# Softmax denominators of an eight-head attention: from accumulators on ScalarE and a transposed reciprocal, to a column of ones beside the values

## The chip, the cores and the metric

The kernel runs on one core of a Trainium2 chip. A core has a matrix engine (TensorE, PE in the profile), a vector engine (VectorE, DVE), a scalar engine (ScalarE, ACT), a general engine (GpSimd, POOL) and 16 DMA engines whose queue the sync engine (SP) fills. Each engine works off its own instructions in the order in which they are written, and engines wait for each other by semaphores. The metric is the device time of one execution in microseconds (us); lower is better.

## What is computed

Three layers run over 8 sequences of 374 tokens with 128 features: a gated recurrence, an attention layer with relative positions, and a mixture of 16 experts with a shared one. The change lies in the attention's softmax:

```python
B, S, D = x.shape                       # 8, 374, 128
H, hd = (NUM_HEADS, HEAD_DIM)           # 8 heads of 16
...
content = jnp.einsum('bhqd,bhkd->bhqk', q + bias_u, k)
pos_score = _rel_shift(jnp.einsum('bhqd,hpd->bhqp', q + bias_v, p))
attn = jax.nn.softmax((content + pos_score) * scale, axis=-1)
out = jnp.einsum('bhqk,bhkd->bhqd', attn, v)
out = out.transpose(0, 2, 1, 3).reshape(B, S, D) @ Wo.T + bo
```

After it come a layer norm, the choice of 4 of 16 experts for each token, and the experts.

## The kernel before

The program has three stages. The first (to about 75 us) is the recurrence. The second (to about 477 us) is the attention, a software pipeline over the 8 sequences, here called batches: while batch b is in its softmax, the projections of b+1 are made ("nxt" in the code) and the output, norm and routing of b-1 are finished ("prev"). The third is the experts' matmuls.

A batch's attention is 24 units (8 heads times 3 tiles of 128 query rows), two at a time: 12 slots, n = 0 to 11, written out for every engine in the same order (`pe_body`, `act_body`, `dve_body`). Queries and keys are 374 wide and padded to 384. In slot n:

- PE makes the content scores of the next slot's two units (`content`, L1002), two position products (`positions`, L1011), then transposes the probabilities of the slot before (`probs_transposes`, L1021) and multiplies transposed probabilities with values (`weighted_values`, L985).
- DVE adds content and position scores and takes their least (the operation at L1565; the scores are negated, so the least is the maximum), and copies transposed probabilities out of PSUM (L1579).
- ACT takes the two exponentials (`exponential`, L1272) and copies two position products out (`position_out`, L1261), which SP writes to memory and reads back shifted.

Between these stand the side jobs, listed in `side_jobs` as (slot, behind, name, index): "behind" 0 puts a job ahead of the transposes of that slot on PE, 1 behind them. All side jobs share one PSUM bank (`bank[7]`, `mi`): PE may write the next only when an engine has emptied the one before (`misc_free`). DVE's part of a job with behind 0 in slot n comes at the end of DVE's slot n, ahead of the scores of slot n+1.

The sums of the softmax are accumulated on ACT: each exponential also writes the sum of its row into `rowsum` (`accum_out`), a column for each unit. In slot 0 of the next batch DVE takes the reciprocal of all 24 columns (L1570, 128x24, `inv_ready`). Job `rt` in slot 2 transposes them (L952), DVE copies them out (`inv_T`, L1468), jobs `rb` in slots 3 and 4 spread them over the 32 rows that each head of a group of four has (L954, with the constant `head_rows`), and DVE multiplies `oT`, the transposed attention output, by what they left in PSUM (L1471). ACT copied `oT` out of PSUM, the first four heads in slot 10, the other four in slot 4 of the next batch (L1297, L1292, `oT_copied`). Job `wo` in slot 5 is the output projection (L958); DVE adds the residual (L1474) and takes the norm's statistics.

Each head's 16 value columns stand in `v_pad` at the start of 32 columns, of which the other 16 are zero.

Of the kernel before, what the change touches and what calls it, by code (L numbers as in the profile page):

```python
# [16 lines left out]
P = 128  # L17
# [3 lines left out]
NT = 3  # L21
# [160 lines left out]
def side_jobs(att, prev, nxt):  # L182

    jobs = []
    if att:
        jobs += [(1, 0, "squ", 2), (2, 1, "sk", 3), (3, 1, "squ", 3)]
    if prev:
        jobs += [(2, 0, "rt", 0), (3, 0, "rb", 0), (4, 0, "rb", 1), (5, 0, "wo", 0), (6, 1, "x2t", 0), (7, 0, "gate", 0),
                 (9, 0, "count", 0)]
# [14 lines left out]
LOOP = B - 4  # L204
DVE_PER_BATCH = 26

# [10 lines left out]
def build(nc, a, out):  # L217
    ctx = ExitStack()
    with ctx:
# [6 lines left out]
        def sem(name):  # L226
            return ctx.enter_context(nc.semaphore(name))
# [13 lines left out]
        tri = sb("tri", [P, P])  # L241
        head_rows = sb("head_rows", [NH, 2, P])
        template = sb("template", [P, 4, P])
# [72 lines left out]
        probs = sb("probs", [P, 4, TP])  # L316
        rowsum = sb("rowsum", [P, UNITS])
        inv_rowsum = sb("inv_rowsum", [P, UNITS])
        probsT = sb("probsT", [P, 2, QUAD, NT, P])
        oT = sb("oT", [P, 2, TP])  # L320
        inv_T = sb("inv_T", [NH, TP])
        h2 = sb("h2", [P, NT, D])
# [92 lines left out]
        probsT_ps, probsT_sb, av_done = sem("probsT_ps"), sem("probsT_sb"), sem("av_done")  # L415
        inv_ready, oT_copied = sem("inv_ready"), sem("oT_copied")
        x2_ready, h2_kept = sem("x2_ready"), sem("h2_kept")
# [196 lines left out]
        def _(pool):  # L614
# [3 lines left out]
            def pw(sem_, value):  # L618
# [13 lines left out]
                                     pattern=[[1, P]], channel_multiplier=-1))  # L632
            step.did(g.affine_select(out=head_rows[:, :, :], in_=ones[0:NH, :].unsqueeze(1).to_broadcast([NH, 2, P]), compare_op=ALU.is_ge,
                                     fill=0.0, base=0, pattern=[[P, 2], [1, P]], channel_multiplier=-HP))
# [6 lines left out]
            step.did(g.affine_select(out=head_rows[:, :, :], in_=head_rows[:, :, :], compare_op=ALU.is_ge, fill=0.0, base=HP - 1,  # L641
                                     pattern=[[-P, 2], [-1, P]], channel_multiplier=HP))
            for n, spread in enumerate((spread_q_hi, spread_q_lo, spread_k_hi, spread_k_lo)):
# [194 lines left out]
        def _(pe):  # L838
# [90 lines left out]
            def side(b, pos_in_list, name, j):  # L929
# [11 lines left out]
                elif name in ("sqv", "squ", "sk"):  # L941
# [6 lines left out]
                    ins = mm(mi[:, 0:TP], sl[:, j, :], lo[:, 0:TP], start=False, stop=True)  # L948
                elif name == "rt":
                    pe.wait_ge(inv_ready, b)  # L950
                    for t in range(NT):
                        ins = tr(mi[0:NH, t * P:(t + 1) * P], inv_rowsum[:, t * NH:(t + 1) * NH], ident[:])  # L952
                elif name == "rb":
                    ins = mm(mi[:, 0:TP], head_rows[:, j, :], inv_T[:, :], start=True, stop=True)  # L954
                elif name == "wo":
# [213 lines left out]
        def _(act):  # L1169
# [93 lines left out]
            def exponential(b, n, i):  # L1263

                quad, t, e, pair = duo(n)
                act.wait_ge(scored, UNITS * b + 2 * n + i + 1)
                if i == 0:
                    wait(act, probsT_ps, DUOS * b + n - 1)
                if n == 0 and i == 0:
                    wait(act, inv_ready, b)  # L1270
                col, k = t * NH + 2 * pair + i, 2 * (n % 2) + i
                f(probs[:, k, 0:T], score[n % 2][:, i, :], ACT.Exp, bias=least[:, k:k + 1], scale=-1.0,  # L1272
                  accum_out=rowsum[:, col:col + 1]).then_inc(probs_ready, 1)

# [123 lines left out]
        def _(dve):  # L1398
# [57 lines left out]
            def dve_side(b, i, name, j, part):  # L1456

                n = jobs_before(b) + i
                if name not in ("v", "rt", "rb", "wo", "gate", "count"):
                    return  # L1460
                if part == 0:
                    dve.wait_ge(misc_ps, n + 1)
                if (name, part) == ("v", 0):
                    wait(dve, v_pad_ready, b + 1)
                    v.tensor_tensor(v_rows[:, :, :], mi[:, 0:TP].rearrange("p (t d) -> p t d", t=NT),
                                    bv_row[:, :].unsqueeze(1).to_broadcast([P, NT, D]), ALU.add).then_inc(misc_free, 1)
                elif (name, part) == ("rt", 0):
                    v.tensor_copy(inv_T[:, :], mi[0:NH, 0:TP]).then_inc(misc_free, 1)  # L1468
                elif (name, part) == ("rb", 0):
                    dve.wait_ge(oT_copied, 2 * b - 1 + j)  # L1470
                    v.tensor_tensor(oT[:, j, :], oT[:, j, :], mi[:, 0:TP], ALU.mult).then_inc(misc_free, 1)  # L1471
# [75 lines left out]
            def dve_body(b, att, prev, nxt, slots=range(DUOS)):  # L1547
# [9 lines left out]
                for n in slots:  # L1557
                    quad, t, e, pair = duo(n)
                    for i in range(2 if att else 0):
                        if i == 0:  # L1560
# [6 lines left out]
                                               accum_out=least[:, k:k + 1]).then_inc(scored, 1)  # L1567
                    if n == 0 and prev:
                        dve.wait_ge(probs_ready, UNITS * b)
                        v.reciprocal(inv_rowsum[:, :], rowsum[:, :]).then_inc(inv_ready, 1)  # L1570
                    sides(2 * n)
# [208 lines left out]
```

## Time and profile before

| | us |
|---|---|
| median of 3 runs | 1401.59 (1401.44 to 1403.95) |
| profiled execution, its own time | 1401.25 |
| its span, first to last instruction | 1399.5 |

| engine | busy us, share of the span |
|---|---|
| PE | 1278.8, 91% |
| ACT | 996.8, 71% |
| DVE | 987.7, 71% |
| POOL | 660.8, 47% |

The span is what the profile's instructions cover; 1.75 us lie around it. Busy shares are an average over stages with different limits, so a change in the attention is read from the attention's part of the trace: from the order of time on each engine, with the idle time ahead of an instruction and what ended it.

### The profile page before, as it was taken

What the parts mean: (1) busy time and instruction counts of PE and PEld (TensorE: products, weight loads), DVE (VectorE), ACT (ScalarE), POOL (GpSimd) and SP (SyncE); (2) the same over time, 40 slices, a digit from 0 to 9 for tenths busy, and PEclk for the clock granted to TensorE, in tenths of its full rate; (3) what the DMA queues carried; (4) which work ended last, traced back from release to release, by engine and by line L of the source; (5) the groups of instructions that cost most, each with busy time, mean ns of one, the idle gap of its engine ahead of it and who ended that gap; (6) DMA issues with size and microseconds to landing.
All of it is one profiled execution on the core that took longest, in us unless ns stands there. A gap on an engine that the chain in (4) does not pass through costs nothing.

```text
span 1399.5 us, 26773 instructions
## 1 busy us (share of the span) xinstructions
PE 1278.8 (91%) x7585; PEld 993.8 (71%) x7585; DVE 987.7 (71%) x2255; ACT 996.8 (71%) x2012; POOL 660.8 (47%) x593
## 2 busy tenths in 40 slices
PE   6768887888888899999999999999999999999994
PEld 4435554555555587888888888888888888888873
DVE  3715677766767587677777787777777777777772
ACT  3458787778766255567777787887777877777762
POOL 5610143244325430012655566666656666666662
PEclk9958999999989599999999999999999999999997
DMA  2057777777885114413545455555545545555512
GB/s 73 12 186 260 260 266 245 265 268 252 280 288 180 47 41 131 121 56 97 130 99 129 96 145 144 140 135 136 141 125 142 142 133 137 143 144 144 142 14 55
DMA packets 180147, 208.00 MB, mean 149 GB/s; under 512 B 13553, under 2 KB 143600, under 8 KB 179952
## 3 DMA queue, kind: packets, MB, share of 16 engines
q1 hardware_dynamic: 159152, 191.98, 42.7%
q0 software_dynamic: 20928, 15.22, 7.2%
q8 instruction: 31, 0.51, 0.2%
q14 instruction: 36, 0.29, 0.1%
HBM read 135.55 MB, written 73.13 MB: 149 GB/s over the span
## 4 chain that ended last, share of the span: by engine, by line
PE 72%; ACT 8%; DVE 6%; issue 6%; POOL 4%; DMA 2%; SPq 1%; DVEq 0%; ACTq 0%; POOLq 0%
PE bank L1093 12%; PE bank L1095 12%; PE bank L1094 12%; PE bank L1112 6%; PE bank L1113 6%; PE bank L1114 6%; ACT probs L1272 3%; PE bank L1021 2%; PE bank L1011 2%; ACT pos_out L1261 2%; PE bank L985 2%; DMA pos_scores<-pos_out 1%; PE bank L947 1%; PE bank L1076 1%; PE bank L1084 1%
## 5 line engine op out<-in xcount | busy, mean ns | idle before, releaser
L1680 DVE TENSOR_TENSOR g_lo<-bank,g_hi 128x512 fp32r<-128x512 f32 (+2 forms) x415 | 281.8, 679 | 153.2 <-ACT g_hi L1344 147.3
L1344 ACT CAST g_hi<-bank 128x512 fp32r<-128x512 f32 (+2 forms) x415 | 240.3, 579 | 194.9 <-DVE bank L1724 192.6
L1724 DVE TENSOR_TENSOR bank<-act_a,bank 128x512 f32<-128x512 f32 (+2 forms) x415 | 283.3, 683 | 34.5 <-PE bank L1095 11.6
L1369 ACT ACTIVATE act_a<-bank 128x512 f32<-128x512 f32 (+2 forms) x415 | 245.5, 592 | 28.8 <-PE bank L1095 21.1
L799 POOL DMA_INDIRECT token_sums<-y_rows,row_id x124 | 194.3, 1567 | 55.1 <-issue 34.4
L1095 PE MATMUL bank<-x_hi,lo_hnT 128*128 128x512 f32 (+1 forms) x550 | 217.4, 395 | 0.0
L1112 PE MATMUL bank<-g_hi,hi 128*128 128x512 f32 (+3 forms) x495 | 175.7, 355 | 6.6 <-DVE g_lo L1680 6.5
L1113 PE MATMUL bank<-g_lo,hi 128*128 128x512 f32 (+3 forms) x495 | 175.7, 355 | 0.0
L1114 PE MATMUL bank<-g_hi,lo 128*128 128x512 f32 (+3 forms) x495 | 174.8, 353 | 0.0
L1272 ACT ACTIVATE probs<-score,least 128x374 f32<-128x374 f32 x192 | 118.5, 618 | 63.5 <-DVE least L1565 48.0
L742 POOL TENSOR_TENSOR lo<-raw,hi 128x768 fp32r<-128x768 f32 (+2 forms) x120 | 154.2, 1374 | 18.6 <-ACT hi L1252 18.6
L742 POOL TENSOR_TENSOR lo_HX<-raw,hi_k_stack 128x384 fp32r<-128x384 f32 (+1 forms) x40 | 76.0, 1911 | 173.7 <-ACT hi_k_stack L1252 173.7
L742 POOL TENSOR_TENSOR lo_hnT<-raw,hi_p_stack 128x384 fp32r<-128x384 f32 (+1 forms) x40 | 71.9, 1798 | 158.4 <-ACT hi_p_stack L1252 158.4
L1095 PE MATMUL bank<-x_hi,lo_HX 128*128 128x256 f32 (+3 forms) x440 | 133.4, 303 | 0.0
L1095 PEld LDWEIGHTS bank<-x_hi,lo_hnT 128*128 128x128 f32 (+1 forms) x550 | 102.3, 186 | 25.2
L1261 ACT COPY pos_out<-bank 128x511 f32<-128x511 f32 x192 | 106.2, 590 | 18.8 <-DMA pos_scores<-pos_out 8.5
L1579 DVE COPY probsT<-bank 128x384 f32<-128x384 f32 x192 | 97.2, 548 | 27.7 <-PE bank L1021 15.3
L1093 PE MATMUL bank<-x_hi,hi_qv_stack 128*128 128x512 f32 (+1 forms) x275 | 113.1, 411 | 1.0 <-DVE x_lo L1607 1.0
L1112 PEld LDWEIGHTS bank<-g_hi,hi 128*128 128x128 f32 (+1 forms) x495 | 93.3, 188 | 23.4 <-DVE g_lo L1680 8.7
L1094 PE MATMUL bank<-x_lo,hi_qv_stack 128*128 128x512 f32 (+1 forms) x275 | 108.8, 395 | 0.0
L1094 PE MATMUL bank<-x_lo,hi_p_stack 128*128 128x512 f32 (+1 forms) x275 | 108.7, 395 | 0.0
L1093 PE MATMUL bank<-x_hi,hi_p_stack 128*128 128x512 f32 (+1 forms) x275 | 108.6, 395 | 0.0
(255 smaller groups left out, 2694.4 us busy)
## 6 DMA issues: line engine op xcount, KB each, us to landing
raw<-in_ffn_w SPq DMA_DIRECT2D x78, 682.5 KB
pos_scores<-pos_out SPq DMA_DIRECT2D x96, 512.0 KB, 4.6
pos_in<-pos_scores SPq DMA_DIRECT2D x192, 187.0 KB, 3.9
raw<-in_ffn_w SPq DMA_DIRECT2D x39, 640.0 KB
xe<-dispatched_x SPq DMA_DIRECT2D x23, 288.0 KB, 2.8
dispatched_x<-pad_rows SPq DMA_DIRECT2D x16, 144.0 KB, 1.9
xe<-dispatched_x SPq DMA_DIRECT2D x16, 144.0 KB, 2.2
token_sums<-y_rows,row_id POOLq DMA_INDIRECT x124
```

The lines of the kernel that those rows point to most:

```text
L742: ins = g.tensor_tensor(lo[s][0:rows, part], raw[s][0:rows, part], hi[s][0:rows, part].bitcast(F32), ALU.subtract)
L799: pool.indirect_dma_start(sum_dram[:, :], bass.IndirectOffsetOnAxis(row_id[:, one.s, t:t + 1], 0), y_rows[:, one.s, t, :], None, compute_o ...
L1093: mm(dst, hi[one.ws][:, cols_], x_hi[:, one.s, 0:n], start=True, stop=False)
L1094: mm(dst, hi[one.ws][:, cols_], x_lo[:, one.s, 0:n], start=False, stop=False)
L1095: ins = mm(dst, lo[one.ws][:, cols_], x_hi[:, one.s, 0:n], start=False, stop=True)
L1112: mm(dst, wh, gh, start=k == 0, stop=False)
L1113: mm(dst, wh, gl, start=False, stop=False)
L1114: ins = mm(dst, wl, gh, start=False, stop=k == FC - 1)
L1344: nc.scalar.copy(g_hi[0:rows, buf, 0:w], bank[3 + buf][0:rows, 0:w]).then_inc(g_hi_ready, 1)
L1369: f(act_a[0:rows, buf, 0:w], bank[buf][0:rows, 0:w], ACT.Silu).then_inc(silu_ready, 1)
L1680: v.tensor_tensor(g_lo[0:rows, buf, 0:w], bank[3 + buf][0:rows, 0:w], g_hi[0:rows, buf, 0:w].bitcast(F32), ALU.subtract).then_inc(g_lo_rea ...
L1724: v.tensor_tensor(bank[3 + buf][0:rows, 0:w], act_a[0:rows, buf, 0:w], bank[3 + buf][0:rows, 0:w], ALU.mult).then_inc(product_ready, 1)
```

## The change

Column 16 of every head's 32 in `v_pad` is set to one. The product of probabilities and values then has the row sum in row 16 of each head's 32, copied out with `oT`. Job `rt`, the accumulators, `rowsum`, `inv_rowsum`, `inv_T`, the 128x24 reciprocal and their semaphore `inv_ready` go. Jobs `rb` multiply `oT` by a constant 128x128 matrix `head_sum`, which spreads row 16 over the head's 32 rows; they wait for `oT_copied` on PE. DVE takes the reciprocal of the 128x384 result in PSUM, waits for it, and multiplies.

```diff
@@ side_jobs
     if prev:
-        jobs += [(2, 0, "rt", 0), (3, 0, "rb", 0), (4, 0, "rb", 1), (5, 0, "wo", 0), ...
+        jobs += [(3, 0, "rb", 0), (4, 0, "rb", 1), (5, 0, "wo", 0), ...
...
-DVE_PER_BATCH = 26
+DVE_PER_BATCH = 28
@@ POOL, at the start
-            step.did(g.affine_select(out=head_rows[:, :, :], ...
+            step.did(g.affine_select(out=head_sum[:, :].rearrange("p (i c) -> p i c", i=QUAD),
+                                     in_=ones[:, :].rearrange("p (i c) -> p i c", i=QUAD), compare_op=ALU.is_equal, fill=0.0,
+                                     base=-HD, pattern=[[-HP, QUAD], [0, HP]], channel_multiplier=1))
+
+            step.did(g.memset(v_pad[:, :, :, HD:HD + 1], 1.0))
...
-            step.did(g.affine_select(out=head_rows[:, :, :], in_=head_rows[:, :, :], ...
@@ PE, side
-                elif name == "rt":
-                    pe.wait_ge(inv_ready, b)
-                    for t in range(NT):
-                        ins = tr(mi[0:NH, t * P:(t + 1) * P], inv_rowsum[:, t * NH:(t + 1) * NH], ident[:])
                 elif name == "rb":
-                    ins = mm(mi[:, 0:TP], head_rows[:, j, :], inv_T[:, :], start=True, stop=True)
+                    pe.wait_ge(oT_copied, 2 * b - 1 + j)
+                    ins = mm(mi[:, 0:TP], head_sum[:, :], oT[:, j, :], start=True, stop=True)
@@ ACT, exponential
-                if n == 0 and i == 0:
-                    wait(act, inv_ready, b)
-                col, k = t * NH + 2 * pair + i, 2 * (n % 2) + i
-                f(probs[:, k, 0:T], score[n % 2][:, i, :], ACT.Exp, bias=least[:, k:k + 1], scale=-1.0,
-                  accum_out=rowsum[:, col:col + 1]).then_inc(probs_ready, 1)
+                k = 2 * (n % 2) + i
+                f(probs[:, k, 0:T], score[n % 2][:, i, :], ACT.Exp, bias=least[:, k:k + 1], scale=-1.0).then_inc(probs_ready, 1)
@@ DVE, dve_side and dve_body
-                elif (name, part) == ("rt", 0):
-                    v.tensor_copy(inv_T[:, :], mi[0:NH, 0:TP]).then_inc(misc_free, 1)
                 elif (name, part) == ("rb", 0):
-                    dve.wait_ge(oT_copied, 2 * b - 1 + j)
+                    step.did(v.reciprocal(mi[:, 0:TP], mi[:, 0:TP]))
+                    step.settle()
                     v.tensor_tensor(oT[:, j, :], oT[:, j, :], mi[:, 0:TP], ALU.mult).then_inc(misc_free, 1)
...
-                    if n == 0 and prev:
-                        dve.wait_ge(probs_ready, UNITS * b)
-                        v.reciprocal(inv_rowsum[:, :], rowsum[:, :]).then_inc(inv_ready, 1)
```

On DVE, from the end of slot 2 to the scores of slot 4 in a batch of the middle, before (the rows at L1565 are the scores and their least; "ISA" is their form; L1468 empties `rt`, L1471 is the multiply behind the first `rb`):

```order
L1468 COPY inv_T<-bank 8x384 [waits misc_ps]
L1565 ISA score_76,least<-bank,pos_in 128x374 [waits probs_ready,pos_read7,content_ps]
L1565 ISA least 128x1
L1565 ISA score_76,least<-bank,pos_in 128x374 [waits probs_ready,pos_read10]
L1565 ISA least 128x1
L1579 COPY probsT<-bank 128x384 [waits probsT_ps]
L1579 COPY probsT<-bank 128x384
L1471 TENSOR_TENSOR oT<-oT,bank 128x384 [waits oT_copied,misc_ps]
L1565 ISA score,least<-bank,pos_in 128x374 [waits probs_ready,pos_read2,content_ps]
```

The same place in the changed kernel, whose line numbers are smaller (L1555 for L1565, L1566 for L1579, L1461 for L1471):

```order
L1555 ISA score_76,least<-bank,pos_in 128x374 [waits probs_ready,pos_read7,content_ps]
L1555 ISA least 128x1
L1555 ISA score_76,least<-bank,pos_in 128x374 [waits probs_ready,pos_read10]
L1555 ISA least 128x1
L1566 COPY probsT<-bank 128x384 [waits probsT_ps]
L1566 COPY probsT<-bank 128x384
L1459 RECIPROCAL bank<-bank 128x384 [waits misc_ps]
L1461 TENSOR_TENSOR oT<-oT,bank 128x384 [waits dve_step]
L1555 ISA score,least<-bank,pos_in 128x374 [waits probs_ready,pos_read2,content_ps]
```

The copy of `inv_T` is gone, and a reciprocal of 128x384 stands ahead of the multiply, with the scores of slot 4 queued behind both. The same pair stands at the end of slot 4.

On PE, in slot 4 of such a batch, from the position products to the next content scores, before (L954 is the second `rb`, L947 and L948 the job `sqv` behind the transposes):

```order
L1011 MATMUL bank<-p_stack,qv_stack 128x512
L155 REGISTER_ALU
L954 MATMUL bank<-inv_T,head_rows 128x384 [waits misc_free]
L1021 MATMUL bank<-ident,probs 128x128 [waits probsT_sb,probs_ready]
L1021 MATMUL bank<-ident,probs 128x128 x5
L155 REGISTER_ALU [waits v_pad_ready,probsT_sb]
L985 MATMUL bank<-probsT,v_pad 32x128 [waits oT_copied]
L985 MATMUL bank<-probsT,v_pad 32x128 x7
L155 REGISTER_ALU
L947 MATMUL bank<-hi_qv,spread_q_hi 128x384 [waits misc_free]
L948 MATMUL bank<-lo_qv,spread_q_lo 128x384
```

and in the changed kernel:

```order
L1006 MATMUL bank<-p_stack,qv_stack 128x512
L155 REGISTER_ALU
L949 MATMUL bank<-oT,head_sum 128x384 [waits oT_copied,misc_free]
L1016 MATMUL bank<-ident,probs 128x128 [waits probsT_sb,probs_ready]
L1016 MATMUL bank<-ident,probs 128x128 x5
L980 MATMUL bank<-probsT,v_pad 32x128 [waits oT_copied,v_pad_ready,probsT_sb]
L980 MATMUL bank<-probsT,v_pad 32x128 x7
L155 REGISTER_ALU
L945 MATMUL bank<-hi_qv,spread_q_hi 128x384 [waits misc_free]
L946 MATMUL bank<-lo_qv,spread_q_lo 128x384
```

The `rb` product keeps its place ahead of the transposes, and now waits for `oT_copied` there; the job behind it waits for `misc_free` as before.

## Rows read from the trace of the kernel before

**Rows 1.** Busy time by stretch; columns: stretch, length, each engine, PEclk, DMA share, GB/s.
```profile
200.00:247.00 47.00, 39.47 (x344) 24.45 (x335) 32.99 (x121) 36.02 (x95) 17.70 (x21) 0.96 0.75 258
560.00:1400.00 840.00, 814.15 (x4428) 693.57 (x4426) 629.62 (x1082) 627.68 (x1120) 468.81 (x319) 0.99 0.46 120
```

**Rows 2.** The line of the 128x24 reciprocal: count, duration ns min/median/max, first and last start.
```profile
L1570 DVE RECIPROCAL inv_rowsum<-rowsum x8: 295/299/299, 144.9 to 466.3; 128x24 f32<-128x24 f32 x8
```

**Rows 3.** Groups by line and shape, 150 to 560 us: busy us, mean ns | idle before.
```profile
L1471 DVE TENSOR_TENSOR oT<-oT,bank 128x384 f32<-128x384 f32 x16 | 8.9, 554 | 15.2 <-PE bank L954 15.2
...
L1570 DVE RECIPROCAL inv_rowsum<-rowsum 128x24 f32<-128x24 f32 x7 | 2.1, 298 | 0.0
...
L1483 DVE TENSOR_TENSOR logits<-bank,rb_row 128x48 f32<-128x48 f32 x8 | 1.7, 208 | 15.6 <-PE bank L966 15.6
...
L1532 DVE RECIPROCAL exp_sum<-exp_sum 128x3 f32<-128x3 f32 x8 | 1.4, 176 | 0.3
```

**Rows 4.** In order of time, batch b = 3, slots 0 to 2: start, duration us.
```profile
235.80 0.08 DVE L1565 DVE_READ_ACCUMULATOR2_ANT least<- 128x1 f32 x1
...
236.66 0.61 ACT L1272 ACTIVATE probs<-score,least 128x374 f32<-128x374 f32 x1 [2.04 <-DVE inv_rowsum L1570]
237.18 0.19 ACT L1272 ACTIVATION_READ_ACCUMULATOR probs<-score,least 128x1 f32 x1
237.27 0.46 ACT L1241 CAST k_stack<-bank 128x384 fp32r<-128x384 f32 x1
...
237.85 0.91 PE L935 MATMUL bank<-hnb,wT 128*128 128x384 f32 x2 [0.69 <-ACT k_stack L1241]
...
241.95 0.44 PE L947 MATMUL bank<-hi_qu,spread_q_hi 128*128 128x384 f32 x1 [0.45 <-ACT t_k L1237]
...
244.92 0.49 PE L1011 MATMUL bank<-p_stack,qv_stack 64*128 64x512 f32 x2 [0.43 <-ACT qv_stack L1241]
245.35 0.49 PE L952 MATMUL bank<-ident,inv_rowsum 128*8 128x128 f32 x3
245.68 0.82 PE L1021 MATMUL bank<-ident,probs 128*128 128x128 f32 x6
```

**Rows 5.** The same batch, slots 3 to 6.
```profile
248.19 0.91 PE L954 MATMUL bank<-inv_T,head_rows 8*128 8x384 f32 x2
...
250.76 0.44 PE L1002 MATMUL bank<-k_stack,qu_stack 64*128 64x374 f32 x2
...
251.47 0.91 PE L954 MATMUL bank<-inv_T,head_rows 8*128 8x384 f32 x2
...
254.95 0.50 PE L1011 MATMUL bank<-p_stack,qv_stack 64*128 64x512 f32 x2 [0.27 <-ACT qv_stack L1241]
255.38 1.60 PE L958 MATMUL bank<-wT,oT 128*128 128x128 f32 x12
...
260.15 0.44 PE L1002 MATMUL bank<-k_stack,qu_stack 64*128 64x374 f32 x2 [2.15 <-DVE least L1565]
...
251.32 0.48 ACT L1292 COPY oT<-bank 128x384 f32<-128x384 f32 x1
...
249.22 0.55 DVE L1471 TENSOR_TENSOR oT<-oT,bank 128x384 f32<-128x384 f32 x1 [0.94 <-PE bank L954]
```

**Rows 6.** As rows 1, around the idle time in slot 5 of two batches.
```profile
262.00:264.00 2.00, 2.00 (x22) 1.25 (x20) 1.66 (x6) 1.41 (x4) 1.43 (x2) 0.50 0.51 169
...
307.00:309.00 2.00, 1.64 (x19) 1.13 (x23) 2.00 (x8) 2.00 (x7) 0.19 (x1) 1.00 0.73 277
```

**Rows 7.** In order of time: batch b = 6, and the start of the experts.
```profile
398.43 1.07 ACT L1261 COPY pos_out<-bank 128x511 f32<-128x511 f32 x2 [3.68 <-DMA pos_scores<-pos_out]
...
475.44 0.55 DVE L1471 TENSOR_TENSOR oT<-oT,bank 128x384 f32<-128x384 f32 x1 [1.00 <-PE bank L954]
...
477.46 0.79 PE L1093 MATMUL bank<-x_hi,hi_qv_stack 128*128 128x512 f32 x1 [1.03 <-DVE x_lo L1607]
...
480.18 2.76 PE L958 MATMUL bank<-wT,oT 128*128 128x128 f32 x12
```

More of the change, by code:

```diff
@@ L187, in side_jobs @@
     if prev:
-        jobs += [(2, 0, "rt", 0), (3, 0, "rb", 0), (4, 0, "rb", 1), (5, 0, "wo", 0), (6, 1, "x2t", 0), (7, 0, "gate", 0),
+        jobs += [(3, 0, "rb", 0), (4, 0, "rb", 1), (5, 0, "wo", 0), (6, 1, "x2t", 0), (7, 0, "gate", 0),
                  (9, 0, "count", 0)]
@@ L241, in build @@
         tri = sb("tri", [P, P])
-        head_rows = sb("head_rows", [NH, 2, P])
+        head_sum = sb("head_sum", [P, P])
         template = sb("template", [P, 4, P])
@@ L316, in build @@
         probs = sb("probs", [P, 4, TP])
-        rowsum = sb("rowsum", [P, UNITS])
-        inv_rowsum = sb("inv_rowsum", [P, UNITS])
         probsT = sb("probsT", [P, 2, QUAD, NT, P])
         oT = sb("oT", [P, 2, TP])
-        inv_T = sb("inv_T", [NH, TP])
         h2 = sb("h2", [P, NT, D])
@@ L415, in build @@
         probsT_ps, probsT_sb, av_done = sem("probsT_ps"), sem("probsT_sb"), sem("av_done")
-        inv_ready, oT_copied = sem("inv_ready"), sem("oT_copied")
+        oT_copied = sem("oT_copied")
         x2_ready, h2_kept = sem("x2_ready"), sem("h2_kept")
@@ L632, in _ @@
                                      pattern=[[1, P]], channel_multiplier=-1))
-            step.did(g.affine_select(out=head_rows[:, :, :], in_=ones[0:NH, :].unsqueeze(1).to_broadcast([NH, 2, P]), compare_op=ALU.is_ge,
-                                     fill=0.0, base=0, pattern=[[P, 2], [1, P]], channel_multiplier=-HP))
+            step.did(g.affine_select(out=head_sum[:, :].rearrange("p (i c) -> p i c", i=QUAD),
+                                     in_=ones[:, :].rearrange("p (i c) -> p i c", i=QUAD), compare_op=ALU.is_equal, fill=0.0,
+                                     base=-HD, pattern=[[-HP, QUAD], [0, HP]], channel_multiplier=1))
+            step.did(g.memset(v_pad[:, :, :, HD:HD + 1], 1.0))
             for n, copies in enumerate(((0, 2), (1, 3), (0, 1), (2, 3))):
@@ L640, in _ @@
             step.settle()
-            step.did(g.affine_select(out=head_rows[:, :, :], in_=head_rows[:, :, :], compare_op=ALU.is_ge, fill=0.0, base=HP - 1,
-                                     pattern=[[-P, 2], [-1, P]], channel_multiplier=HP))
             for n, spread in enumerate((spread_q_hi, spread_q_lo, spread_k_hi, spread_k_lo)):
@@ L1263, in exponential @@
             def exponential(b, n, i):
-                quad, t, e, pair = duo(n)
                 act.wait_ge(scored, UNITS * b + 2 * n + i + 1)
@@ L1458, in dve_side @@
                 n = jobs_before(b) + i
-                if name not in ("v", "rt", "rb", "wo", "gate", "count"):
+                if name not in ("v", "rb", "wo", "gate", "count"):
                     return
```

## The prediction

> **What bounds the kernel now.** I read the busy time by stretch first. In the experts' stage PE is busy 814.15 of 840.00 us [rows 1]: that stage is PE's, the change doesn't touch it, and what the attention loses or gains moves it as a whole. In a batch of the attention no engine is full: PE has 39.47 of 47.00 us, ACT 36.02, DVE 32.99 [rows 1]. So the busy shares decide nothing there; the order of time does. The batches follow each other at (466.3 - 144.9) / 7 = 45.9 us on average, from the starts of a line that runs once in each [rows 2].
>
> In order of time, look for who ends PE's idle times. In slots 0 to 2 it is ACT: PE waits 0.69, 0.45 and 0.43 us for ACT's copies, and ACT itself sat idle 2.04 us until DVE's reciprocal of the row sums was done [rows 4]. In slots 3 and 4 PE has no gap: from the first `rb` to the next content scores are 250.76 - 248.19 = 2.57 us, and from the second `rb` to the position products and `wo` 254.95 - 251.47 = 3.48 us [rows 5]. But a loop runs through DVE there: `rb` on PE, the multiply on DVE, then the scores of the next slot, queued behind it, then the next content scores on PE, which wait for them. In slot 5 the loop shows: PE idles 2.15 us until DVE has the next scores, which stand behind the residual and the norm [rows 5].
>
> **The part that costs: the 128x384 reciprocal.** The trace has reciprocals of two sizes, 3 elements at 176 ns and 24 at 298 ns [rows 3]. That is (298 - 176) / 21 = 5.8 ns an element, where the multiplies need (554 - 208) / 336 = 1.03 ns (128x384 against 128x48 [rows 3]). For 384 elements I take 176 + 381 x 5.8 = 2.39 us, and 0.08 us for the wait between it and the multiply, an estimate: 2.47 us, twice a batch. The size is far outside the two rows, so I bound it. If it ran like the multiply it would take 0.55 us [rows 3], 0.63 with the wait. If the small ones hide a part of a dearer element, it could be 8 times the multiply's 1.03 ns, 176 + 381 x 8.2 = 3.3 us. I take the slope between the two rows because both are this instruction.
>
> The Trainium skill (VectorE: DVE Perf Modes, First, the fixed hardware budget) says that Reciprocal runs as a hardware iterative divide "with a repeat count of 8". By that rule an element would cost eight steps, and the sum below would end near the third rival. The rows' 5.8 ns is 5.6 of the multiply's, so they agree with the kind and not with the count.
>
> **Where it lies.** In slot 3 DVE's multiply starts at 249.22, 1.03 us after `rb` [rows 5]; the reciprocal goes in between. Scores of slot 4 stand behind it, PE's next content scores wait for them, and the whole 2.47 us is on the path. The job `squ` behind the transposes waits for the bank too, but is done before the scores are. In slot 4 the same comes again, less 0.40 us: there PE's queue and not DVE set the next content scores, so the delay to the position products is 2.07. In between PE now waits for ACT's copy of `oT` ahead of the second `rb`; that copy ran from 251.32 to 251.80 while `rb` ran from 251.47 [rows 5], and in the new spacing it ends about 0.30 us after PE could start. Transposes and the products with values stand behind this wait, but the reciprocal then covers them. Sum: 2.47 + 0.30 + 2.07 = **+4.84 us a batch**.
>
> **The part that gains.** (a) The first exponential no longer waits for the reciprocal: its scores were ready at 235.88 and it started at 236.66 [rows 4], so 0.7 us. (b) The accumulator's read is a row of 0.19 us, of which the next instruction waits 0.09 (237.18 to 237.27 [rows 4]); there are 24 a batch. By slot 2 ACT is 0.7 + 5 x 0.09 = 1.15 us ahead, and PE's three waits of 1.57 us in sum shrink by about that: I take 1.2. (c) Without `rt` PE's transposes come 245.68 - 245.35 = 0.33 us sooner [rows 4]; DVE's copy of `inv_T` was not on the path. (d) In slots 7 to 11 PE waits for ACT again, and four accumulator reads lie ahead of it, 0.4. Sum: **-1.9 us a batch**. The product of `oT` has as many columns as the old one, so `rb` costs the same; the ones ride in columns that were multiplied as zeros; POOL's constants are made long before their use. All that is nothing.
>
> **PE's clock.** Idle time on PE can lower its granted clock. After the 2.15 us gap of slot 5 the clock stood at 0.50, its lower level, in 262 to 264 us, but after the like gap of the next batch it stayed at 1.00 [rows 6]. The change puts gaps of about 2.1 and 1.8 us into slots 3 and 4, since PE has some 2 us of work there and waits over 4. If the clock falls, `rb` and `wo` run at the low level; `wo` then takes 2.76 in place of 1.60 us [rows 5, 7], and with `rb` and the position products I estimate 2.0 us a batch. Half of the batches, as in rows 6, makes 1.0 a batch.
>
> **The sum.** Batches 1 to 5: 5 x (4.84 - 1.9) = +14.6. Batch 6: there the weights' load slows the position scores' transfers and ACT idles 3.68 us for one [rows 7]; some 2.5 us of the delay go into such waits, so 4.84 - 1.9 - 2.5 = +0.4. Batch 7, which has no next batch to project: about 1.0 of the gain, +3.8. The tail: `rb` and multiply twice in a row, and the experts' first matmul waits for what DVE does behind the last multiply (475.44 to 477.46 [rows 7]): 2 x 2.47 less 0.75 for `rt` and 0.75 of slack, +3.4. Batch 0 has only the accumulators, -0.4. That is +21.8, and 7 batches x 1.0 for the clock +7: **+28.8 us**. The profiled execution took 1401.25 us, 0.34 under the median, which is less than the runs' spread. 1401.25 + 28.8 = 1430.
>
> **Rivals.**
> 1. *The accumulators were the dear part* (faster). If the large reciprocal streams like a multiply, it costs 0.63 us in slot 3 and 0.23 in slot 4, with the 0.30 for `oT`: +1.16 a batch against -1.9. Over the same batches, -0.74 x 5 - 1.9 in batch 6, +0.2 in batch 7, nothing in the tail, -0.4 in batch 0, that is -6: 1395. It decides below about 1.0 us for one reciprocal. Against it stands that 24 elements already need 298 ns. 0.05.
> 2. *Slack takes most of it.* Batches end in waits on other engines (0.27 to 2.15 us in rows 4 and 5), and if half of the 4.84 went into them, each batch would lose 0.5, the clock included perhaps 1: about 1408. Against it: every step from `rb` to the residual waits for the one before. 0.07.
> 3. *Eight steps an element.* 3.3 us in place of 2.4, on the path 14 times: +13, so 1443. 0.13.
> 4. *The change leaves the ones unused*, PE still waiting as before: excluded in practice, since the old path is gone from the code; 0.01 for other mishaps, with any time.
>
> The forecast itself has 0.74. Its own range goes from no fall of the clock, 1401 + 22 less an error of 7 in what slack takes, 1415, to the clock low in all seven batches, +7, 1437, and 4 more for the reciprocal. For 8 in 10 the range takes in rival 3: 1413 to 1444. A measurement of this kernel can tell about 0.2%, 2.8 us, from no change. Faster by more than that 0.05 (rival 1), within it 0.03 (the end of rival 2), slower 0.92.
>
> **What would show it.** The 128x384 reciprocal on DVE near 2.4 us, 16 of them; the once-a-batch distance from 45.9 to 49 or 50 us; PE idle for 1.8 us and more ahead of the `squ` and `sqv` jobs of slots 3 and 4, ended by DVE's multiply; no ACT wait for a reciprocal in slot 0 and no accumulator read; the experts' stage as long as before. The prediction is wrong if the reciprocal is near the multiply's 0.55 us, or if PE's gaps in slots 3 and 4 stay under 1 us though it is not.

## The result, and the profile after

| | before | after |
|---|---|---|
| median of 4 runs, us | 1401.51 (1396.56 to 1403.95) | 1450.15 (1447.74 to 1451.6) |
| profiled execution, its own time | 1401.25 | 1447.74 |
| its span | 1399.5 | 1446.0 |
| mean granted clock of TensorE | 0.952 | 0.934 |

The ratio is 1.035, with a 95% interval from 1.0318 to 1.0382. The change costs 48.6 us where 28.8 were forecast; 1450 lies 6 us above the range. Ratios and intervals, here and below, are those of undisturbed executions alone, so where a kernel's executions differ much, as in run 6, the ratio is not that of the medians. The two profiled spans differ by 46.5 us, and the rows below are read against that. The profiled execution of the changed kernel is the fastest of its four; the others had mean clocks of 0.921 to 0.930.

The line of the new reciprocal, as rows 2 show the old one (count, duration ns min/median/max, first and last start):

```profile
L1459 DVE RECIPROCAL bank<-bank x16: 2566/2567/2567, 157.7 to 518.2; 128x384 f32<-128x384 f32 x16
```

The groups by line and shape, 150 to 560 us, that answer to rows 3 (busy us, mean ns | idle before):

```profile
L1459 DVE RECIPROCAL bank<-bank 128x384 f32<-128x384 f32 x16 | 41.1, 2567 | 28.6 <-PE bank L949 28.6
...
L949 PE MATMUL bank<-oT,head_sum 128*128 128x384 f32 x32 | 20.7, 742 | 4.7 <-DVE oT L1461 2.9 <-ACT oT L1283 1.4 <-ACT k_stack L1236 0.2
...
L945 PE MATMUL bank<-hi_qu,spread_q_hi 128*128 128x384 f32 x26 | 11.5, 441 | 18.7 <-DVE oT L1461 15.6 <-ACT t_k L1232 2.1 <-DVE before L1505 0.8
L945 PE MATMUL bank<-hi_qv,spread_q_hi 128*128 128x384 f32 x24 | 11.3, 472 | 7.9 <-DVE oT L1461 7.4 <-POOL lo_qv L702 0.5
...
L1461 DVE TENSOR_TENSOR oT<-oT,bank 128x384 f32<-128x384 f32 x16 | 8.9, 554 | 0.5
```

There are sixteen reciprocals of 2.57 us, 41.1 us in sum, each with PE's product ahead of it and the multiply right behind it. The multiply kept its 554 ns. PE's jobs behind the transposes did not wait for the multiply before. Now `squ` in slot 3 waits 15.6 us in sum for it, and `sqv` in slot 4 waits 7.4.

Slots 3 to 6 of batch b = 3 on PE, as rows 5 (start, duration us; in brackets the idle time ahead and what ended it; L997 are the content scores, L1006 the position products, L953 is `wo`):

```profile
259.31 0.91 PE L949 MATMUL bank<-oT,head_sum 128*128 128x384 f32 x2
260.06 0.82 PE L1016 MATMUL bank<-ident,probs 128*128 128x128 f32 x6
260.81 0.43 PE L980 MATMUL bank<-probsT,v_pad 118*32 118x128 f32 x8
263.47 0.44 PE L945 MATMUL bank<-hi_qu,spread_q_hi 128*128 128x384 f32 x1 [2.23 <-DVE oT L1461]
...
264.47 0.68 PE L997 MATMUL bank<-k_stack,qu_stack 64*128 64x374 f32 x2 [0.25 <-DVE least L1555]
...
265.56 1.62 PE L949 MATMUL bank<-oT,head_sum 128*128 128x384 f32 x2
...
270.43 0.69 PE L945 MATMUL bank<-hi_qv,spread_q_hi 128*128 128x384 f32 x1 [0.96 <-DVE oT L1461]
...
272.08 0.79 PE L1006 MATMUL bank<-p_stack,qv_stack 64*128 64x512 f32 x2
272.80 2.93 PE L953 MATMUL bank<-wT,oT 128*128 128x128 f32 x12
...
278.90 0.44 PE L997 MATMUL bank<-k_stack,qu_stack 64*128 64x374 f32 x2 [1.31 <-DVE least L1555]
```

and the same time on DVE:

```profile
260.26 2.57 DVE L1459 RECIPROCAL bank<-bank 128x384 f32<-128x384 f32 x1 [1.66 <-PE bank L949]
262.86 0.55 DVE L1461 TENSOR_TENSOR oT<-oT,bank 128x384 f32<-128x384 f32 x1
263.39 0.55 DVE L1555 CUSTOM_DVE_ANT_0 score<-bank,pos_in 128x374 f32<-128x374 f32 x1
...
267.22 2.57 DVE L1459 RECIPROCAL bank<-bank 128x384 f32<-128x384 f32 x1 [1.87 <-PE bank L949]
...
275.88 0.56 DVE L1464 TENSOR_TENSOR h<-bank,HX 128x384 f32<-128x384 f32 x1 [3.64 <-PE bank L953]
```

The loop is the one forecast: product, reciprocal, multiply, scores, next content scores. From the first `rb` to the content scores that PE makes in slot 4, for slot 5, it now goes 259.31 to 271.37, where before it took 248.19 [rows 5] to 254.23:

```profile
254.23 0.44 PE L1002 MATMUL bank<-k_stack,qu_stack 64*128 64x374 f32 x2
```

That is 12.1 us where it was 6.0. Part of it is in the durations. Behind the gap of 2.23 us the second `rb` takes 1.62 us where 0.91 stood, and `wo` 2.93 in place of 1.60 [rows 5]. DVE's residual waits 3.64 us for it, so the slow `wo` is on the path. The prediction had priced this for half of the batches, and it is in all seven: from the start of `wo` to the residual it takes 2.50 to 3.08 us in each, where it was 1.64 to 1.76 before.

The granted clock says why (columns as rows 1):

```profile
262.00:264.00 2.00, 0.53 (x2) 0.30 (x2) 1.97 (x5) 0.00 (x0) 1.51 (x3) 0.95 0.96 332
264.00:276.00 12.00, 10.76 (x50) 7.20 (x50) 6.46 (x13) 5.40 (x11) 1.48 (x2) 0.50 0.76 263
...
280.00:294.00 14.00, 13.96 (x85) 9.15 (x85) 8.68 (x36) 8.36 (x18) 1.96 (x2) 0.53 0.54 181
```

PE stands at 0.50, its lower level of 1.2 GHz, from the end of the first gap through slot 4 and `wo`, and again behind the gap of slot 5. In this batch before, only a few microseconds around 262 were at that level [rows 6]. Over the stretch from the first to the last sequence's values (the line that makes `v_rows`, once a batch) the mean clock was 0.94 before, first fence, and is 0.87 after, second:

```profile
102.00:424.00 322.00, 272.30 (x2216) 168.78 (x2215) 217.72 (x778) 251.55 (x656) 95.53 (x112) 0.94 0.78 264
```

```profile
104.00:456.00 352.00, 290.63 (x2194) 183.01 (x2195) 245.68 (x777) 236.32 (x488) 95.41 (x112) 0.87 0.71 241
```

Since PE is always at one of its two levels, full speed or half, a mean of 0.87 over 352 us means 2 x 0.13 x 352 = 92 us at the lower one, against 2 x 0.06 x 322 = 39 us before; as the means have two decimals, each is known to 3 or 4 us.

**Where the 46.5 us lie.** The starts of `v_rows` are 45.9 us apart before, first line, and 50.3 after, second:

```profile
L1465 DVE TENSOR_TENSOR v_rows<-bank,bv_row x8: 557/558/559, 102.4 to 423.8; 128x384 f32<-128x384 f32 x8
...
L1456 DVE TENSOR_TENSOR v_rows<-bank,bv_row x8: 557/557/558, 103.8 to 456.0; 128x384 f32<-128x384 f32 x8
```

Interval by interval they grew by 0.0 (batch 0), 4.6, 6.2, 9.3, 5.5, 6.1 (batches 1 to 5, +31.7 in sum) and -0.9 us (batch 6). From the last of them to the experts' first matmul it is 66.0 us where it was 53.7, +12.4 for batch 7 and the tail. Another 1.4 us lies ahead of the first, where the change did nothing, and 1.9 us in the experts' stage. That stage is what it was: PE 814.65 us busy in 840 at a clock of 0.99, against rows 1.

```profile
606.00:1446.00 840.00, 814.65 (x4418) 690.71 (x4415) 628.80 (x1080) 627.92 (x1118) 468.29 (x319) 0.99 0.46 120
```

The interval of a batch has three parts, and the change does something else in each. In us, from the starts in the traces:

| | `v_rows` to first `rb` (slots 0 to 2) | first `rb` to the residual (slots 3 to 5) | residual to next `v_rows` |
|---|---|---|---|
| batches 1 to 5, mean, before | 13.55 | 8.89 | 23.59 |
| batches 1 to 5, mean, after | 12.43 | 16.41 | 23.53 |
| batch 6, before | 13.10 | 9.46 | 27.54 |
| batch 6, after | 12.34 | 15.84 | 21.04 |

So the part with the reciprocals loses 7.5 us a batch, and the part ahead of it gains 1.1 us in the same batch. The third part differs from batch to batch (21.0 to 26.9 us after, 22.7 to 24.3 before in batches 1 to 5) with how much of it runs at the lower clock. In batch 6 it had 6.5 us of slack, in which the loss of the second part is gone.

### The profile page after: what moved, and what is told of

It reads as the page before. It is cut to its first block, busy times and chain, and to the rows that moved or that the text cites. A ratio compares the mean times of both kernels' runs of the same rounds, so it can differ in the third digit from the quotient of the medians.

```text
span 1446.0 us, 26517 instructions
## 1 busy us (share of the span) xinstructions
PE 1304.2 (90%) x7561; PEld 1010.6 (70%) x7561; DVE 1027.7 (71%) x2255; ACT 981.9 (68%) x1820; POOL 658.9 (46%) x593
## 4 chain that ended last, share of the span: by engine, by line
PE 72%; DVE 9%; issue 6%; ACT 6%; POOL 4%; DMA 1%; SPq 0%; DVEq 0%; POOLq 0%; ACTq 0%
PE bank L1090 12%; PE bank L1089 12%; PE bank L1088 12%; PE bank L1108 6%; PE bank L1107 6%; PE bank L1109 6%; DVE bank L1459 3%; PE bank L1016 2%; PE bank L1006 2%; PE bank L980 2%; PE bank L953 2%; PE bank L997 1%; PE bank L949 1%; ACT probs L1264 1%; ACT pos_out L1256 1%
## 5 line engine op out<-in xcount | busy, mean ns | idle before, releaser
L1566 DVE COPY probsT<-bank 128x384 f32<-128x384 f32 x192 | 97.8, 551 | 25.8 <-PE bank L980 14.8
L1555 DVE CUSTOM_DVE_ANT_0 score<-bank,pos_in 128x374 f32<-128x374 f32 x192 | 96.9, 543 | 16.6 <-PE bank L997 8.2
```

## The experiments

Each was timed against the kernel before on the same chip. "After" is the changed kernel. The theory, A: the reciprocals stand on the path, 16 times their duration, and the rest of the 48.6 us is what the gaps do to PE's clock. The rivals: the product with `head_sum` or its wait costs; the accumulators were worth something or nothing; the clock's fall lies in slack.

**1. After, without the long reciprocals.**

```diff
-                    step.did(v.reciprocal(mi[:, 0:TP], mi[:, 0:TP]))
-                    step.settle()
                     v.tensor_tensor(oT[:, j, :], oT[:, j, :], mi[:, 0:TP], ALU.mult)...
```

> The changed kernel without the 128x384 reciprocal and its wait: the output is multiplied by the sums instead of divided, so this leaves work out. Theory A (the reciprocal, twice a batch in front of the next scores, and the PE clock that falls in its gaps, are the whole loss; the rest of the change gains what was forecast, some 1.6 us a batch): below the kernel before, about 1390 us. Theory B (the rest of the change gains nothing: ACT's earlier start and the missing accumulator reads are taken up by other waits, and the wait for the oT copy on PE costs): 1401 to 1405 us. Both: PE clock back at 0.95.

Measured: 1392.55 us (1389.78 to 1398.95), ratio 0.9929 [0.9898, 0.996]. The whole loss is in these sixteen instructions and what they cause: 1450.15 - 1392.55 = 57.6 us, 3.6 us for each instruction of 2.57. The other parts, the products with `head_sum` and PE's wait for `oT` among them, don't cost but gain some 10 us.

**2. The kernel before, with the same reciprocal put ahead of both multiplies.**

```diff
                 elif (name, part) == ("rb", 0):
+                    step.did(v.reciprocal(mi[:, 0:TP], mi[:, 0:TP]))
+                    step.settle()
                     dve.wait_ge(oT_copied, 2 * b - 1 + j)
```

> The kernel before with the same in-place 128x384 reciprocal and its wait put ahead of the two multiplies of a batch (the result is then scaled by the sums: an extra step, not the reference). Theory A: the loss without the gains, 10 to 12 us above the changed kernel, about 1461 us. Theory B: as slow as the changed kernel, about 1450 us.

Measured: 1453.12 us (1445.4 to 1458.7), ratio 1.0383 [1.0341, 1.0424]. The reciprocals alone make the loss. But A had added the 10 us of run 1 and said 1461. With the reciprocals in both, the two kernels are only 3 us apart, within the spread of their runs. That does not show that the gain of the other parts is gone: from `v_rows` to the first `rb`, batches 1 to 5 take 13.8 us on average here, as in the kernel before, and 12.4 in after. The gain of slots 0 to 2 stands beside the reciprocals, and the whole times, which move by several us with the clock, are too coarse for it.

**3. After, with the accumulators back** (written, read by nobody).

```diff
-                f(probs[:, k, 0:T], score[n % 2][:, i, :], ACT.Exp, bias=least[:, k:k + 1], scale=-1.0).then_inc(...)
+                f(probs[:, k, 0:T], score[n % 2][:, i, :], ACT.Exp, bias=least[:, k:k + 1], scale=-1.0,
+                  accum_out=rowsum[:, col:col + 1]).then_inc(...)
```

> The changed kernel with the 24 accumulator outputs a batch on ACT put back (written, never read). Theory A: four to nine of the 24 reads a batch lie on the path at 0.09 us each, so 3 to 6 us slower than the changed kernel, about 1455 us. Theory B: ACT now has slack all through a batch, no difference, 1450 us.

Measured: 1449.8 us (1446.48 to 1452.82), ratio 1.0352 [1.031, 1.0394]. That is no difference from after that these runs can tell; the interval takes in some 6 us either way. In after the first exponential of a slot waits for DVE's scores, here in slot 10 of batch 2 and slot 0 of batch 3:

```profile
240.92 0.61 ACT L1264 ACTIVATE probs<-score,least 128x374 f32<-128x374 f32 x1 [1.24 <-DVE least L1555]
...
248.20 0.61 ACT L1264 ACTIVATE probs<-score,least 128x374 f32<-128x374 f32 x1 [1.39 <-DVE least L1555]
```

and with the accumulator reads back it waits about as long in both places:

```profile
238.28 0.61 ACT L1266 ACTIVATE probs<-score,least 128x374 f32<-128x374 f32 x1 [1.14 <-DVE least L1558]
238.79 0.19 ACT L1266 ACTIVATION_READ_ACCUMULATOR probs<-score,least 128x1 f32 x1
...
245.83 0.61 ACT L1266 ACTIVATE probs<-score,least 128x374 f32<-128x374 f32 x1 [1.38 <-DVE least L1558]
```

In slot 0 the kernel before waited 2.04 us, for the reciprocal [rows 4]. That ACT waits there doesn't make the reads free in the whole batch: from `v_rows` to the first `rb` the mean of batches 1 to 5 is 12.67 us here and 12.43 in after, 0.24 us a batch. That is under 2 us a run, too little for the times to show.

**4. After, with PE kept busy in slots 3 and 4:** the transposes there are done three times over.

```diff
-                            probs_transposes(b, n)
+                            probs_transposes(b, n, 3 if prev and n in (3, 4) else 1)
```

> The changed kernel, with the transposes of slots 3 and 4 done three times over in batches that have a predecessor: 12 more matmuls of 128x128 in each of the two gaps in which PE waits for the reciprocal, same result. Theory A, with the clock as a large part (PE's gaps lower its clock in every batch, and wo, rb and the transposes behind run at half speed): clock above 0.95, and 10 to 25 us faster than the changed kernel, 1425 to 1440 us. Rival: the low clock only slows work that waits anyway, 1448 to 1452 us.

Measured: 1438.13 us (1435.24 to 1447.13), ratio 1.0284 [1.0236, 1.0332]. More work on PE makes the kernel 12 us faster; the mean clock of the profiled execution is 0.951, after 0.934.

**5. After, with every long reciprocal taken twice.**

```diff
+                    step.did(v.reciprocal(mi[:, 0:TP], mi[:, 0:TP]))
+                    step.settle()
                     step.did(v.reciprocal(mi[:, 0:TP], mi[:, 0:TP]))
                     step.settle()
```

> The changed kernel with two 128x384 reciprocals in a row, each with its wait, ahead of each multiply (so it multiplies by the sums again: not the reference). Theory A (every reciprocal lies on the path, 14 to 16 a run): 16 x 2.6 = 42 us more for the time itself, and few more for the clock, which has fallen already: 1490 to 1500 us. Rival (the first one cost as much as it did because it tipped the clock and a wait, and later time hides in slack): under 1475 us.

Measured: 1492.99 us (1491.85 to 1495.66), ratio 1.0671 [1.0645, 1.0697], so 42.8 us more than after: 16 x 2.67. The row of the second reciprocal shows 2.57 us again, and the wait between the two lies on the path with it. The second dose costs its duration and little else, as the clock is already low: here, as in after, `wo` runs at the lower level in all seven batches (2.5 to 3.1 us to the residual). The first dose cost 57.6, some 15 us more than that.

**6. The kernel before, with one long reciprocal of 8 partitions a batch:** it is taken where `inv_T` is copied out of PSUM, in slot 2.

```diff
-                        v.reciprocal(inv_rowsum[:, :], rowsum[:, :]).then_inc(inv_ready, 1)
+                        v.tensor_copy(inv_rowsum[:, :], rowsum[:, :]).then_inc(inv_ready, 1)
...
-                    v.tensor_copy(inv_T[:, :], mi[0:NH, 0:TP]).then_inc(misc_free, 1)
+                    v.reciprocal(inv_T[:, :], mi[0:NH, 0:TP]).then_inc(misc_free, 1)
```

> The kernel before, with its 128x24 reciprocal replaced by a copy, and the copy of inv_T in slot 2 by a reciprocal of 8x384 out of PSUM: one long reciprocal a batch in place of two, over 8 partitions in place of 128, same result. Theory A (cost by the length of a row, not by partitions): 2.57 us for it again, some 2.0 us on the path of each of 8 batches and part of the clock's loss, 1418 to 1430 us. Rival (fewer partitions, cheaper): its row well below 2 us and the time within 5 us of the kernel before.

Measured: 1430.24 us (1417.03 to 1446.47), ratio 1.0128 [1.0098, 1.0158]. One long reciprocal a batch costs some 18 us by the ratio and 28 by the medians. Its executions differ by 29 us, and the clock differs with them: 1417.03 us at 0.947, 1436.37 at 0.931, 1446.47 at 0.919. The row of the reciprocal, first, beside that of run 2 over all partitions, second (each group over the attention):

```profile
L1468 DVE RECIPROCAL inv_T<-bank 8x384 f32<-8x384 f32 x8 | 20.4, 2544 | 7.9 <-PE bank L952 7.9
```

```profile
L1470 DVE RECIPROCAL bank<-bank 128x384 f32<-128x384 f32 x16 | 41.1, 2567 | 21.4 <-PE bank L954 21.4
```

Eight partitions cost what 128 do: the length along the row is the price. The old shape, 24 elements a row over 128 partitions, is what made it 0.3 us.

**7. After, with the reciprocal and the multiply behind the next scores on DVE.**

```diff
-PARTS_AT = {"gate": (0, 1, 2), ...
+PARTS_AT = {"rb": (1,), "gate": (0, 1, 2), ...
```

> The changed kernel, with DVE's part of the two jobs rb moved behind the scores of the next slot; PE's order is untouched. If what costs is that the next scores are queued behind the reciprocal on DVE: the scores' 0.95 us a slot comes off, and 10 to 20 us in all, 1430 to 1440 us. Rival: the shared PSUM bank, which PE's next side job waits for until the multiply is done, holds PE as long as before, and at most 0.3 us a slot comes off: 1443 to 1450 us.

Measured: 1442.56 us (1436.65 to 1444.3), ratio 1.029 [1.0259, 1.0322]. It gains 7.6 us, less than either end of what was expected if the order on DVE had been all, and next to the rival's 1443. PE still waits, for the bank that all side jobs share, in both slots:

```profile
263.96 0.44 PE L945 MATMUL bank<-hi_qu,spread_q_hi 128*128 128x384 f32 x1 [2.24 <-DVE oT L1461]
...
270.49 0.44 PE L945 MATMUL bank<-hi_qv,spread_q_hi 128*128 128x384 f32 x1 [1.62 <-DVE oT L1461]
```

So the reciprocal holds PE in two ways, through the scores queued behind it and through the shared bank, and freeing one leaves the other, with its gap and what follows for the clock.

**8. The kernel before, with its small reciprocal ahead of the scores of slot 0**, so that the first exponential waits for nothing but its scores.

```diff
+                    if n == 0 and prev:
+                        dve.wait_ge(probs_ready, UNITS * b)
+                        v.reciprocal(inv_rowsum[:, :], rowsum[:, :]).then_inc(inv_ready, 1)
                     for i in range(2 if att else 0):
...
-                    if n == 0 and prev:
-                        dve.wait_ge(probs_ready, UNITS * b)
-                        v.reciprocal(inv_rowsum[:, :], rowsum[:, :]).then_inc(inv_ready, 1)
```

> The kernel before, with its 128x24 reciprocal moved ahead of the scores of slot 0, where DVE idles; accumulators and all else stay. It takes away the wait of ACT's first exponential alone. Theory A (most of the gain that the run without the long reciprocal shows is this wait and not the accumulator reads): 0.7 to 0.8 us in each of 7 batches, 1395 to 1398 us beside 1401 to 1403 for the kernel before. Rival: the gain came from the accumulator reads and the transposes, no difference here.

Measured: 1401.4 us (1391.87 to 1408.3), ratio 0.9991 [0.9967, 1.0016]: no difference that the times show. The wait of 2.04 us [rows 4] is 1.55 now and is put down to the scores:

```profile
234.66 0.61 ACT L1272 ACTIVATE probs<-score,least 128x374 f32<-128x374 f32 x1 [1.55 <-DVE least L1568]
```

Half a microsecond a batch was to be had there, and it does reach the first `rb`: from `v_rows` it is 13.03 us on average over batches 1 to 5, where it was 13.55. Over seven batches that is some 3.5 us, which lies inside the interval (4.6 us faster to 2.2 slower). So this run says what the wait is worth by its trace, and its times neither show it nor rule it out.

**9. After, with PE kept busy in slots 3, 4 and 5:** transposes four, three and three times over.

```diff
+                            probs_transposes(b, n, {3: 4, 4: 3, 5: 3}.get(n, 1) if att and prev else 1)
```

> The changed kernel, with the transposes of the probabilities done four times over in slot 3 and three times over in slots 4 and 5 (the same values are written each time), so that PE works where it would idle behind the reciprocals and behind the residual. In the run with slots 3 and 4 alone the time fell from 1450 to 1438 and the mean granted clock rose from 0.934 to 0.951. Theory A (some 15 us of the 48 are the clock, and the fall begins at these gaps): with slot 5 filled too the clock is near 0.955 or more, and the time 1432 to 1438. Rival B (the gain of that run was chance, since this kernel's runs differ by some us): 1445 to 1452.

Measured: 1427.25 us (1425.75 to 1431.37), ratio 1.0173 [1.0141, 1.0205]. That is 22.9 us less than after, better than A's 1432. The attention's clock is back at the 0.94 of before:

```profile
102.00:441.00 339.00, 296.82 (x2443) 197.79 (x2444) 245.83 (x777) 235.19 (x488) 95.47 (x112) 0.94 0.73 250
```

PE has some 250 more matmuls in this stretch than in after (2443 against 2194), is busy 6 us longer (296.82 against 290.63), and the stretch is 13 us shorter. In batches 1 and 2, where `wo` runs at full speed again, the part from the first `rb` to the residual takes 13.78 and 14.43 us. That is 5.1 and 5.5 us more than in the kernel before: the price of two reciprocals and their waits without the clock. In after it was 16.29 and 16.69.

**10. The kernel before, with the transposes of slot 5 done three times over.**

```diff
+                            probs_transposes(b, n, {5: 3}.get(n, 1) if att and prev else 1)
```

> The kernel before, with the transposes of the probabilities of slot 5 done three times over: 1.6 us of work on PE in its 2.15 us wait for the scores there. Theory A (the low clock behind this gap is on the path): the low stretch of 3.4 us that most batches show there goes, and with it about 1 us a batch: 1393 to 1398. Rival B (what runs at the low clock there lies in slack, or the wait is as long as DVE makes it and the added work delays DVE's copy): 1400 to 1406.

Measured: 1396.08 us (1391.72 to 1400.3), ratio 0.9947 [0.9917, 0.9977]. That is within A's range. It computes the same and is the fastest of the kernels here that do, ahead of both. The mean clock is 0.961 where the kernel before had 0.952. The gap of slot 5, 2.15 us before, is 0.84:

```profile
253.32 2.13 PE L1021 MATMUL bank<-ident,probs 128*128 128x128 f32 x18
...
256.65 0.44 PE L1002 MATMUL bank<-k_stack,qu_stack 64*128 64x374 f32 x2 [0.84 <-DVE least L1565]
```

**11. The kernel before, with exponentials that write no sums.**

```diff
-                f(probs[:, k, 0:T], ..., ACT.Exp, bias=least[:, k:k + 1], scale=-1.0,
-                  accum_out=rowsum[:, col:col + 1]).then_inc(probs_ready, 1)
+                f(probs[:, k, 0:T], ..., ACT.Exp, bias=least[:, k:k + 1], scale=-1.0).then_inc(probs_ready, 1)
...
-                        v.reciprocal(inv_rowsum[:, :], rowsum[:, :]).then_inc(inv_ready, 1)
+                        v.reciprocal(inv_rowsum[:, :], ones[:, 0:UNITS]).then_inc(inv_ready, 1)
```

> The kernel before with exponentials that write no sums; the 128x24 reciprocal reads a constant of ones, so its wait and everything behind it stay, and the output is not normalised. Theory A (the 10 us that the changed kernel gains without its long reciprocals are the accumulators' reads, 24 a batch at 0.09 us on ACT, which is late next in slots 0 to 2 and 7 to 11): 1391 to 1396. Rival B (they are the job rt and the place of the bank, or the clock): 1399 to 1403.

Measured: 1395.7 us (1389.98 to 1409.21), ratio 0.995 [0.9914, 0.9986], some 6 us less than before. So in the kernel before the accumulators do cost, perhaps half of the 10 us of run 1. The interval reaches from 2 to 12 us, so the split is a rough one. By the trace, `v_rows` to the first `rb` is 0.24 us shorter on average over batches 1 to 5, as in run 3. Of the 1.1 us that after gains there, 0.5 is then the wait of run 8, 0.24 the accumulators, and the rest would be `rt` and the bank it held, which wasn't tried alone.

**12. Run 1 with PE kept busy in slot 5.**

```diff
+                            probs_transposes(b, n, {5: 3}.get(n, 1) if att and prev else 1)
```

> The changed kernel without its long reciprocals (the multiplies take the sums themselves, so the output is not normalised), and with the transposes of slot 5 done three times over. Beside the changed kernel with slots 3 to 5 filled, 1427.25, it prices the reciprocals with PE kept busy on both sides. Theory A (a reciprocal costs its own time and nothing more once the clock stays up): 16 x 2.6 = 42 less, so 1384 to 1389. Rival B (filling gives nothing where slots 3 and 4 have no gap, and the two kernels still differ by more than the reciprocals): 1391 to 1396.

Measured: 1390.4 us (1385.45 to 1394.93), ratio 0.9927 [0.9904, 0.9951]. It gains only 2 us over run 1, which is within the spread, and lies between A's range and B's. With PE kept busy on both sides the reciprocals cost 1427.25 - 1390.4 = 36.9 us, 2.3 us each, less than A's 42; without that 57.6. So about 21 us of the first dose are the clock, by this pair, where run 5 gave 15 by another way. Some of the clock's loss may still be in the 36.9, as `wo` runs slow in batches 3 to 6 of run 9 (2.29 to 2.93 us).

## Why the prediction was wrong

- **PE's clock**, 1.0 us a batch, from "Half of the batches, as in rows 6": the step that failed. The price was about right: 2.0 us a batch was the estimate for `rb`, the position products and `wo` at the lower level, and between after and run 9 the same part differs by 2.5 us in batch 1 and 2.3 in batch 2. But the clock falls in all seven batches and not in half. I took the like gap of the next batch in rows 6, after which it stayed up, as a sign for this case. There are three gaps in a row in each batch here, and the low level that comes with the first lasts through the slower work up to the next. The attention was at the lower level for 92 us where it was 39 before, an increase of 7 or 8 us a batch. Keeping PE busy in the gaps gives back 22.9 us of 48.6 (run 9), and by the difference of runs 9 and 12 the reciprocals bring about 21 of them; run 5 gives 15. The executions of one kernel give a third estimate: the kernel before ran from 1394.84 us at a mean clock of 0.958 to 1414.3 at 0.934, some 8 us for 0.01, and from 0.95, where most of them lie, to the 0.927 of after's four executions that makes 18 us. The forecast had 7.
- **The reciprocal's duration**: 2.39 forecast from the slope of two small sizes, 2.57 measured. Off by 0.18 us, some 2.8 us over the sixteen. The slope was right to 8%; the measured one is (2567 - 298) / 360 = 6.3 ns an element, 6 times the multiply's 1.03. By the third rival's price it would have been 3.3 us. That rival's time, 1443, was nearer to the result than the forecast, but for a reason that isn't there. The Trainium skill has Reciprocal run "with a repeat count of 8" (VectorE: DVE Perf Modes, First, the fixed hardware budget); the trace's price of an element is that of six multiplies and not of eight.
- **Where it lies**: right. It is on the path twice a batch (run 1 takes the loss away, run 2 makes it in the old kernel, and run 5 adds 2.67 us for each more). Without the clock, in batches 1 and 2 of run 9, the two cost 5.1 and 5.5 us a batch, where the forecast had 4.84 and would have had 5.2 with 2.57 us for each. The gap ahead of `squ` in slot 3 came at 2.23 us, where 2.1 stood. The one ahead of `sqv` in slot 4 came at 0.96 and not 1.8, since PE's work before it ran at the lower clock and filled half of it.
- **The part that gains**, -1.9 us a batch: somewhat too large. The gain in slots 0 to 2 is 1.1 us a batch, with the reciprocals in, where (a) to (c) had 1.5: (a) is 0.5 and not 0.7 (run 8), the accumulators' share 0.24 and not 0.45 (run 11). For (d), the third part of a batch takes 22.82 us at full clock with the accumulators (run 10, batches 4 and 5) and 22.44 without (run 12, the same), 0.4 as forecast. In sum 1.5 us a batch, which over seven batches agrees with the 10 us of run 1.
- **The sum.** Batches 1 to 5 were forecast at +3.94 us each with the clock and took 6.3: about +5.3 for the reciprocals, +2.2 for the clock behind them, -1.5 for what gains. The 0.3 that is left over would be more of the lower clock in the third part. Of the 2.4 us that were missing in each, 1.5 are so the clock. Batch 6 was forecast at +1.4 and took -0.9, as its slack was 6.5 us and not 2.5. Batch 7 and the tail were forecast at +8.2 and took 12.4: from the first `rb` to the residual of batch 7 there are 7.1 us more, and in the tail 5.7 where 3.4 stood, as the 1.5 us taken off for `rt` and for slack were not there and the product ran at the lower clock. The rest, 3.3 us, lies outside of what the change touches. For the whole kernel the runs give 36.9 for the reciprocals with PE busy, 21 for the clock they take away, and 9 to 10 less for the rest of the change. That these make 48 to 49 is no check, since the first two are the 57.6 of run 1 split in two.
- **The rivals.** Rival 1 fell with the row of 2.57 us. Rival 2, slack, holds in batch 6 alone. No rival had the clock low in every batch; only the upper end of the forecast's own range had, with 7 us for it.

The order in the tail was as forecast: two reciprocals in a row, one behind the other's multiply, and the experts' first matmul behind both. The first is known from its start at 513.33; then

```profile
516.54 1.65 PE L949 MATMUL bank<-oT,head_sum 128*128 128x384 f32 x2 [2.89 <-DVE oT L1461]
...
518.23 2.57 DVE L1459 RECIPROCAL bank<-bank 128x384 f32<-128x384 f32 x1 [1.74 <-PE bank L949]
...
522.03 0.50 PE L1088 MATMUL bank<-x_hi,hi_qv_stack 128*128 128x512 f32 x1 [2.14 <-DVE x_lo L1594]
```

Here too the product takes 1.65 us at the lower level, where it was 0.91 [rows 5].

## What to carry to other kernels

Take a reciprocal where the rows are short: its time goes by the length of the row, so 24 values in each of 128 partitions cost 0.3 us, and the same values spread along 384 cost 2.57, on 8 partitions as on 128. Price a new wait on PE at more than its length where PE idles near it already: ask how much work stands between this gap and the next and what it takes at the lower clock, and add that to the path if another engine waits for it. And compare the parts of a loop between fixed points of the trace: here a gain of 1.1 us a batch in one part and a loss of 7.5 in the next could both be read so, while the whole times, which differ by several us with the clock, showed neither run 8's half microsecond nor run 3's quarter.

## What the runs showed of the hardware that was not expected

- Work that only repeats made the kernel faster: 12 us with transposes repeated in two slots, 23 us in three, and 5.7 us even in the kernel before (1401.79 to 1396.08). The mean granted clock rose with it, from 0.934 to 0.951 and 0.954, and from 0.952 to 0.961.
- The lower level outlasts the gap. After the gap of 2.23 us that ended at 263.47, PE was at 0.50 over all of 264 to 276 us, though it was busy in 10.76 of the 12 us.
- A reciprocal of 8x384 takes 2.54 us and one of 128x384 takes 2.57: sixteen times the partitions made no difference, while each further element in a row cost 6.3 ns.
